# Relative-position scores in strips of 64 queries: 575 raw columns and two 64-row stores instead of 640 columns and one store

### What is the reference?

```python
rp = (r @ Wr.T).reshape(2 * Lq - 1, H, d_head).transpose(1, 0, 2)
AC = jnp.einsum('bhid,bhjd->bhij', q + u_bias[None, :, None, :], k)
BD = jnp.einsum('bhid,hjd->bhij', q + v_bias[None, :, None, :], rp)
BD = _rel_shift(BD)      # pad one zero column, view as rows of Lq, take the last Lq of each
attn = jax.nn.softmax((AC + BD) * scale, axis=-1)
out = jnp.einsum('bhij,bhjd->bhid', attn, v)
```

### Which lines change?

A tile's window is made as two strips of 64 queries with 575 columns each. The matmuls of a strip use 64 columns of weights and write PSUM rows 0 to 63 or 64 to 127; those of the two strips alternate. A row in SBUF holds 2300 columns, in four chunks of 512 and one of 252, and lies in DRAM at a pitch of 2432 columns, where the second strip starts 64 columns earlier than the pitch would put it. Each pair's store is two transfers of 64 rows. The load has the same runs as before, with another row step.

```diff
@@ -30,9 +30,11 @@
 PARTS_OUT = 2 * SPLITS + SLOTS
 
 PAIRS = NB * H
-WIN = L + P
+STRIP = 64
+WIN = L + STRIP - 1
+PITCH = 2432
 RAWC = TPB * WIN
-CHUNKS = RAWC // L
+CHUNKS = -(-RAWC // L)
 AHEAD = 4
 BD_RING = 3
 GROUP = 2
@@ -72,16 +74,18 @@
 
 def window_pieces():
 
-    pieces = [[] for _ in range(CHUNKS)]
+    pieces = [[[] for _ in range(P // STRIP)] for _ in range(CHUNKS)]
     for i in range(TPB):
-        first = (TPB - 1 - i) * P
-        for shift, lo, hi in ((0, first, L), (1, L, first + WIN)):
-            while lo < hi:
-                at = i * WIN + lo - first
-                n = min(hi - lo, L - at % L)
-                pieces[at // L].append((at % L, n, i * P + shift, lo))
-                lo += n
-    return pieces
+        for strip in range(P // STRIP):
+            q = i * P + strip * STRIP
+            first = L - STRIP - q
+            for shift, lo, hi in ((0, first, L), (1, L, first + WIN)):
+                while lo < hi:
+                    at = i * WIN + lo - first
+                    n = min(hi - lo, L - at % L)
+                    pieces[at // L][strip].append((strip * STRIP, at % L, n, q + shift, lo))
+                    lo += n
+    return [[row[k] for k in range(max(map(len, chunk))) for row in chunk if k < len(row)] for chunk in pieces]
 
 
 PIECES = window_pieces()
@@ -102,7 +106,7 @@
         qu_parts = nc.dram_tensor("qu_parts", (NB, DH, SPLITS, H, L), BF16, kind="Internal").ap()
         k_parts = nc.dram_tensor("k_parts", (NB, DH, SLOTS, H, L), BF16, kind="Internal").ap()
         rp_parts = nc.dram_tensor("rp_parts", (DH, SLOTS, H, 2 * L), BF16, kind="Internal").ap()
-        windows = nc.dram_tensor("windows", (AHEAD, P, RAWC), F32, kind="Internal").ap()
+        windows = nc.dram_tensor("windows", (AHEAD, P * PITCH), F32, kind="Internal").ap()
 
         x = sb("x", [P, T, D])
         eps_col = sb("eps_col", [P, 1])
@@ -234,10 +238,13 @@
             else:
                 eng.wait_ge(S["raw_dve"], g + 1 - act_chunks[g + 1])
 
+        def raw_width(g):
+            return min(L, RAWC - g % CHUNKS * L)
+
         def raw_spot(g):
 
             n, c = divmod(g, CHUNKS)
-            return raw_sb[:, n % 2, c * L:(c + 1) * L]
+            return raw_sb[:, n % 2, c * L:min((c + 1) * L, RAWC)]
 
         lead_chunks = {}
         for j, n in enumerate([0] * 2 + [2] * 10):
@@ -372,17 +379,21 @@
                 after_raw_out(sp, CHUNKS * n + CHUNKS - 1)
                 if n >= AHEAD:
                     sp.wait_ge(window_in[(n - AHEAD) % BD_RING], 16 * ((n - AHEAD) // BD_RING + 1))
-                sp.dma_start(windows[n % AHEAD], raw_sb[:, n % 2, :]).then_inc(window_out[n % 2], 16)
+                at = windows[n % AHEAD]
+                for strip in range(P // STRIP):
+                    rows = slice(strip * STRIP, (strip + 1) * STRIP)
+                    sp.dma_start(bass.AP(at.tensor, at.offset + strip * STRIP * (PITCH - 1), [[PITCH, STRIP], [1, RAWC]]),
+                                 raw_sb[rows, n % 2, :]).then_inc(window_out[n % 2], 16)
 
             def load_window(n):
 
-                sp.wait_ge(window_out[n % 2], 16 * (n // 2 + 1))
+                sp.wait_ge(window_out[n % 2], 16 * (P // STRIP) * (n // 2 + 1))
                 if n == 2:
                     sp.wait_ge(S["turned_w"], TURNS)
                 if n >= BD_RING:
                     sp.wait_ge(S["summed"], TPB * (n - BD_RING + 1))
                 at = windows[n % AHEAD]
-                sp.dma_start(bd[n % BD_RING], bass.AP(at.tensor, at.offset + P - 1, [[RAWC - 1, P], [WIN, TPB], [1, L]]))\
+                sp.dma_start(bd[n % BD_RING], bass.AP(at.tensor, at.offset + STRIP - 1, [[PITCH - 1, P], [WIN, TPB], [1, L]]))\
                     .then_inc(window_in[n % BD_RING], 16)
 
             load_qv(0)
@@ -636,8 +647,8 @@
                 act.wait_ge(S["raw_done"], g + 1)
                 n, c = divmod(g, CHUNKS)
                 if n >= 2:
-                    act.wait_ge(window_out[n % 2], 16 * (n // 2))
-                act.activation(raw_spot(g), raw_bank(g), ACT.Copy).then_inc(S["raw_act"], 1)
+                    act.wait_ge(window_out[n % 2], 16 * (P // STRIP) * (n // 2))
+                act.activation(raw_spot(g), raw_bank(g)[:, 0:raw_width(g)], ACT.Copy).then_inc(S["raw_act"], 1)
 
             for b in range(NB):
                 act.wait_ge(parts_out[b], 16 * PARTS_OUT)
@@ -867,8 +878,8 @@
                 n = g // CHUNKS
                 dve.wait_ge(S["raw_done"], g + 1)
                 if n >= 2:
-                    dve.wait_ge(window_out[n % 2], 16 * (n // 2))
-                dve.tensor_copy(raw_spot(g), raw_bank(g)).then_inc(S["raw_dve"], 1)
+                    dve.wait_ge(window_out[n % 2], 16 * (P // STRIP) * (n // 2))
+                dve.tensor_copy(raw_spot(g), raw_bank(g)[:, 0:raw_width(g)]).then_inc(S["raw_dve"], 1)
 
             def add_scores(U):
 
@@ -1156,8 +1167,9 @@
                         after_raw_out(pe, g - 1)
                 elif g >= AHEAD * CHUNKS + 2:
                     after_raw_out(pe, g - 2)
-                for at, width, q, e in PIECES[c]:
-                    ins = pe.matmul(raw_bank(g)[:, at:at + width], qv_st[0:ROWS, slot, n % GROUP, q:q + P], rp_st[0:ROWS, h, e:e + width],
+                for row, at, width, q, e in PIECES[c]:
+                    ins = pe.matmul(raw_bank(g)[row:row + STRIP, at:at + width], qv_st[0:ROWS, slot, n % GROUP, q:q + STRIP],
+                                    rp_st[0:ROWS, h, e:e + width],
                                     start=True, stop=True)
                 ins.then_inc(S["raw_done"], 1)
 
```

### What did one profiled run look like?

How to read it: one execution, slowest core, us unless ns; L and a number is a source line. 1 busy time by engine, 2 the same in 40 slices (tenths; PEclk the granted TensorE clock), 3 DMA queues, 4 the chain that set the end, 5 groups by cost and what they waited for, 6 DMA issues and landing times.

```text
span 690.2 us, 10345 instructions
## 1 busy us (share of the span) xinstructions
PE 526.0 (76%) x3261; PEld 323.7 (47%) x3261; DVE 402.1 (58%) x970; ACT 339.8 (49%) x671; POOL 269.9 (39%) x365
## 2 busy tenths in 40 slices
PE   2642777899998889798998798899988984666553
PEld 1330445655555555455555555555655553323231
DVE  2660443656654655555556554555655548899976
ACT  1480462655565455554455654555645454633222
POOL 2468001444433434333334333333433341267453
PEclk9985597879988989987889987988999897997687
DMA  8377247999999899999999999899999920000001
GB/s 227 122 217 224 109 162 283 299 387 393 363 353 393 317 384 353 351 378 330 345 376 343 373 348 378 301 374 363 331 394 379 341 104 0 1 0 0 16 16 30
DMA packets 71750, 180.44 MB, mean 261 GB/s; under 512 B 6720, under 2 KB 25152, under 8 KB 63432
## 3 DMA queue, kind: packets, MB, share of 16 engines
q1 hardware_dynamic: 70224, 178.81, 72.2%
q10 hardware_dynamic: 1376, 0.70, 0.4%
q0 software_dynamic: 96, 0.26, 0.3%
HBM read 87.73 MB, written 92.01 MB: 260 GB/s over the span
## 4 chain that ended last, share of the span: by engine, by line
DMA 39%; PE 25%; DVE 16%; ACT 7%; SPq 7%; issue 5%; POOL 1%; ACTq 0%; POOLq 0%; DVEq 0%
DMA windows<-arena 37%; PE bank L1217 5%; PE bank L1160 5%; SPq L339 4%; PE bank L1241 3%; DVE arena L871 2%; PE bank L1231 2%; DVE v_ext L1021 2%; PE bank L1181 2%; DVE xn L1037 2%; ACT arena L640 2%; DMA x<-in_L_attn_w 2%; PE bank L1207 2%; ACT work L667 2%; ACT work L659 1%
## 5 line engine op out<-in xcount | busy, mean ns | idle before, releaser
L497 POOL TENSOR_SCALAR work<-work,s_max 128x512 f32<-128x512 f32 x256 | 177.0, 692 | 320.3 <-DVE s_max L881 320.0
L640 ACT ACTIVATE arena<-bank 128x512 f32<-128x512 f32 x200 | 121.0, 606 | 174.1 <-DMA windows<-arena 120.5
L1217 PE MATMUL bank<-small,work 128*128 128x128 f32 x1024 | 171.6, 294 | 10.6 <-ACT work L659 9.3
L1160 PE MATMUL bank<-rp_st,qv_st 72*128 72x128 bf16 (+2 forms) x768 | 124.4, 273 | 70.7 <-ACT arena L640 55.2
L659 ACT ACTIVATE work<-bank 128x512 f32<-128x512 f32 x256 | 149.7, 610 | 42.9 <-PE bank L1217 41.4
L1217 PEld LDWEIGHTS bank<-small,work 128*128 128x128 f32 x1024 | 135.3, 152 | 53.1 <-POOL work L497 21.3
L881 DVE CUSTOM_DVE_ANT_0 work<-bank,arena 128x512 f32<-128x512 f32 x172 | 117.8, 687 | 72.3 <-PE bank L1207 72.1
L871 DVE COPY arena<-bank 128x512 f32<-128x512 f32 x120 | 83.0, 691 | 95.9 <-PE bank L1160 95.5
L1160 PEld LDWEIGHTS bank<-rp_st,qv_st 72*128 72x128 bf16 x768 | 61.8, 107 | 154.9 <-ACT arena L640 81.9
L1207 PE MATMUL bank<-k_st,qu_st 72*128 72x512 bf16 x256 | 104.0, 406 | 0.0
L1231 PE MATMUL bank<-work,v_ext 128*32 128x512 f32 x512 | 85.1, 744 | 0.7 <-ACT work L659 0.7
(11 more groups left out here) (149 smaller groups left out, 474.0 us busy)
## 6 DMA issues: line engine op xcount, KB each, us to landing
windows<-arena SPq DMA_DIRECT2D x64, 1280.0 KB, 10.1
arena<-windows SPq DMA_DIRECT2D x43, 1024.0 KB, 9.5
w_nat<-windows SPq DMA_DIRECT2D x21, 1024.0 KB, 10.4
qv_st<-qv_parts SPq DMA_DIRECT2D x96, 48.0 KB
qu_st<-qu_parts SPq DMA_DIRECT2D x96, 48.0 KB
k_st<-k_parts SPq DMA_DIRECT2D x96, 48.0 KB
k_parts<-arena SPq DMA_DIRECT2D x20, 128.0 KB, 2.8
rp_st<-rp_parts SPq DMA_DIRECT2D x3, 624.0 KB
```

The costliest lines, as they stand in the source:

```text
L497: pool.tensor_scalar(s_sb[:, U % 4, :], s_sb[:, U % 4, :], -1.0, s_max[:, U % 8:U % 8 + 1], ALU.mult, ALU.add).then_inc(S["shifted"], 1)
L640: act.activation(raw_spot(g), raw_bank(g), ACT.Copy).then_inc(S["raw_act"], 1)
L1160: ins = pe.matmul(raw_bank(g)[:, at:at + width], qv_st[0:ROWS, slot, n % GROUP, q:q + P], rp_st[0:ROWS, h, e:e + width], start=True, stop= ...
L1217: ins = pe.transpose(B(2 + U % 2)[:, c * P:(c + 1) * P], s_sb[:, U % 4, c * P:(c + 1) * P], ident)
```

### How fast was the old version?

| | before |
|---|---|
| time, median of 3 (range) | 696.84 us (694.54 to 697.11) |
| profiled execution, its own time | 692.03 us |
| its span in the profile | 690.2 us |
| busy: TensorE, VectorE, ScalarE, GpSimd | 526.0, 402.1, 339.8, 269.9 us |
| DMA moved | 180.44 MB, mean 261 GB/s |
| granted TensorE clock, mean | 0.855 |
| raw stores | 64 of 1280 KB, median 10.1 us from issue to landing |
| chain that ended last | raw stores 37%, TensorE 25%, VectorE 16%, ScalarE 7% of the span |

### Faster or slower?

The edit cost 7.6% of the run time.

| | before | after |
|---|---|---|
| time, median | 696.11 us | 749.05 us (743.5 to 750.52) |
| ratio | | 1.076 (95% interval 1.070 to 1.081) |
| span of the profiled execution | 690.2 us | 741.7 us |
| DMA moved | 180.44 MB, mean 261 GB/s | 172.02 MB, mean 232 GB/s |
| raw stores, issue to landing, median | 1280 KB in 10.1 us | 2 x 575 KB, 8.0 us each |

The kernel became 7.6% slower. The fewer bytes are there, and so is a lower rate. The first view is busy time by stretch of the kernel after (PE, PEld, DVE, ACT, POOL; granted clock, DMA share, GB/s), which answers to the earlier trace rows.

The account below looks back on a forecast made before the run. The prediction took the DMA queues to bound the kernel between 130 and 560 us. From 697 us it took 22 us for fewer stored bytes and added 4 us for TensorE, giving 679 us, range 664 to 700.

Parts of the forecast that it names:

- only bytes would count: Raw store between 130 and 560 us: 0.133 MB less a pair at 355 GB/s saves 0.375 us a pair.
- fewer bytes stored, shorter last copy, fewer columns a matmul: Raw store: 2300 columns instead of 2560 saves about 22 us over some 60 pairs; VectorE's 0.70 us last copy also shortens.
- 24 instead of 12 raw matmuls and weight loads a pair: TensorE: 12 extra weight loads, up to 107 ns each, add up to 1.3 us a pair; priced at 4 us in all.
- store in two halves: Raw store of each pair: the forecast gave its split into two transfers no price.
- The bound: Between 130 and 560 us DMA queues set the pace, busy 0.96 to 0.99; TensorE is busy 84 to 88 of each 100 us.
- The rival named: TensorE: column groups run serially, raw matmuls take about 3.5 us a pair, kernel about 730 us; chance of any slowdown 0.18.

### Why was the prediction wrong?

**Main cause.** The change stores each pair's raw rows in two transfers, the first from partitions 0 to 63 and the second from 64 to 127. Stores that each read one such half of the partitions slow the stream of transfers. With this split alone, in the kernel before and with its bytes and matmuls unchanged, the time rose from 697.7 to 758.4 us (+8.8%); with as many stores of the same size, one from the even and one from the odd partitions, it was 706.7 us; with the whole change made but the store in one transfer of 128 rows it was 682.1 us (half of that kernel's rows then load other columns, in loads of the same number and size). The DRAM side has no part in it: reading the halves of SBUF into alternate DRAM rows took 760.6 us, reading alternate partitions into the halves of DRAM 705.7 (in both, the rows lie in another order).

What the trace shows of the mechanism: in the stretch that is bound by transfers, the queues' busy share fell from about 0.98 to 0.90 and the rate from 354 to 311 GB/s. Most packets of the store keep their time (a row of 9200 bytes 347 ns, one of 10240 bytes 385 before), but 11.6% of them, where it was 1.3%, take over 1.5 times the median, and the 95th percentile is 705 ns, twice the median. With transfers over alternate partitions long packets are no more frequent than with one transfer (0.4%). So packets become long where all of a transfer's rows lie in one half of the partitions; that they hold each other up there is a reading, and the trace doesn't say at what. The Trainium skill, "SBUF — State Buffer", section "Door 1: The DMA port swizzle", says that partitions 0 to 63 reach only 8 of the 16 ports that DMA has into SBUF and gives 196 against 328 GB/s for 1 MiB; by its table the alternate partitions reach all 16. The runs agree with the rule: +8.8% for halves, +1.7% for alternate partitions. By its figures a store of 1.178 MB in halves would take 6.0 us and over all partitions 3.6, an estimate of 2.4 us a pair or some 150 us in all. The change lost 67 us against the single store, and the measurement decides. Loads over all partitions are in flight beside the stores, which may be why the loss is smaller; no run here tried that, nor another set of partitions that would tell ports from halves.

**The step that failed** was that only bytes would count: that the store would move 0.133 MB less a pair at the 355 GB/s of before. The forecast treated the two transfers of 64 rows as the same transfer in two pieces and gave them no price, neither in the sum nor among the ways to a slower kernel. The rate of before belonged to transfers over 128 partitions and did not carry over. Per pair the bytes saved should have taken 0.375 us from the queues; long packets took nearly all of that back (7.12 us busy before, 7.08 after), and the queues stood idle 0.62 us longer. Against the forecast these are 0.95 us a pair, by estimate some 57 us over the 60 pairs of that stretch, of the 67 us that the split cost.

**What held.** Taken one at a time:

| term | forecast | measured |
|---|---|---|
| fewer bytes stored, shorter last copy, fewer columns a matmul | -22 us, from the bytes | -25 us (whole change with one store 682.1, less 64-query matmuls alone 707.2) |
| 24 instead of 12 raw matmuls and weight loads a pair | +4 us | +9.5 us (707.2 against 697.7) |
| store in two halves | 0 | +67 us (749.1 against 682.1) |

The differences are of medians whose ratios are uncertain by about 0.6% each, some 4 us, so a difference by some 6. Without the split the forecast of 679 us would have stood 3 us from the 682.1 measured, partly by luck: the gain and the price were both larger than forecast. The bound was also read rightly: in that stretch the DMA queues set the pace, not TensorE; the 64-query matmuls alone, with twice as many weight loads and matmuls, cost 1.4%.

**The rival named** for a slower kernel, column groups that run one after the other, did not happen: 1536 raw matmuls of 64 queries took 127.5 us of TensorE's time where 768 of 128 had taken 124.4. A slower kernel came, by another way.

**Left open.** Why the queues idle, the larger part of the loss, isn't shown. SyncE's single issues became up to 2.8 us long, its issuing took 236 of 300 us where it had taken 140, and it waited 53 us where it had waited 151. The number of transfers is not the reason by itself: as many transfers over alternate partitions left the queues full (0.96 to 1.00), with 196 us of issuing against 244 for the halves. Whether the long issues add to the loss or only pass on the slow queue wasn't tried apart. TensorE's granted clock was lower in the slow kernels too (mean 0.827 with the store in halves, 0.856 with it in alternate partitions). With the halves its commonest matmul took 305 ns instead of 294, 4%, and its work was 28% of the chain, so an estimate of what the clock cost is about 1%. The 1.7% that a second transfer costs over alternate partitions isn't split up further.

### What carries over to other kernels?

In a stretch that is bound by transfers, keep each transfer over all partitions: cutting one into two neighbouring halves of SBUF cost 8.8% here, cutting it into alternate partitions 1.7%. A rate read from a trace holds for the shape of transfer it was read from, so a change that saves bytes by reshaping a transfer needs a price for the shape as well. When a change has several parts, price each alone: two of this one together gained 2.2%, and the third, which looked like bookkeeping, lost 10%.

### What did the runs show of the hardware?

- The DRAM side of a store may be cut into halves or alternate rows at the same price (705.7 and 706.7 us); the SBUF side may not (760.6 and 758.4 us where halves).
- A weight load of 64 columns was no shorter than one of 128: 113 ns against 107 by the mean. The loads overlapped, though: 1536 kept the load path busy for 56.6 us, 768 of 128 columns for 61.8. Twelve more such loads and matmuls a pair cost 1.4% all the same, about 0.15 us a pair.
- Beside the slower transfers the instructions that issue them took longer on SyncE: at most 1.5 us each and 140 us of 300 before, up to 2.8 us and 236 after. SyncE's waits for stores to land went from 31.5 us to none, so the slowness shows as issue time in the chain of waits and not as a wait for the DMA.
